# Chunk 0 of an attention and FFN kernel: plain q and k products, low parts written across partitions by VectorE, and a new decay table

## The chip, the core and the metric

One core of one Trainium2 chip. The metric is the device time in microseconds (us) of one execution of the kernel; the time before is the median of three runs.

## What is computed

A block of 16 sequences of 256 tokens, 256 wide. An attention layer without a softmax over the scores: three heads i with a common q, own k and v, a decay table, and a gate over the heads; then a residual and a normalisation; then a gated FFN (1024 wide) that keeps 2 of each 4 values, again with residual and normalisation.

```python
q = x @ Wq
gate = softmax(x @ Wg, axis=-1)
diff = pos[None, :] - pos[:, None]
for i in range(3):
    k, v = x @ Wk[i], x @ Wv[i]
    w = sigmoid(decay_logits[i]) ** maximum(diff - 1, 0) * (diff > 0)
    scores = einsum('btd,bsd->bts', q, k) * w
    blended += gate[..., i:i+1] * einsum('bts,bsd->btd', scores, v)
x = layernorm(x + blended @ Wo * out_scale)
h = silu(x @ w_gate) * (x @ w_up)
x = layernorm(x + keep_2_of_4(h) @ w_down)
```

## The kernel before

The kernel is written engine by engine: each of TensorE (PE), VectorE (DVE), ScalarE (ACT), GpSimd (POOL) and SyncE (SP, which issues most DMAs) has its own list of instructions in fixed order, and semaphores tie the lists together. The order is written out by hand.

The 16 sequences go in 8 chunks of two (512 tokens). Operands of the large products are split into a high and a low part (`_h`, `_l`), both 32-bit types: ACT copies the high part (`high`, L438), DVE or POOL subtracts it from the source (`low`, L685), and TensorE adds three products, high times high, low times high and high times low (`split_product`, L1066 to L1068).

For each chunk n: products give q and the three k (`qk`), v and gate logits (`v`), each with 64 columns per head. A scores product wants 128 rows: `qdup` holds q twice, in partitions 0 to 63 and 64 to 127, with high and low parts side by side, and `kst[i]` holds the high part of head i's k in one half of the partitions and the low part in the other. In chunks 1 to 7 SP's DMAs (`stack`) build them from the split results. Then, for each of two sequences and three heads (u = 0 to 5), `scores` on TensorE, `mask` on DVE (score times table, into one of two buffers `sw`), `retrieve` on TensorE (masked scores times v). `gate` multiplies with the gates, which POOL computes (`gate_softmax`); the blend of the heads is summed, split, transposed (`turn_blend`), multiplied with Wo (`project`), added to x and normalised to x1, and x1 is transposed (`x1T`) for the FFN: `gate_up` (eight groups of 12 products), the choice of 2 of 4 on DVE, and `down`.

In the main loop `turn(c)` weaves the FFN of chunk c with the attention of chunk c+1. Ahead of it stands the opening, which has nothing to weave with: the attention of chunk 0, the q, k and v products of chunk 1, and the splitting of all weights. `first_turn` is the turn of chunk 0 with chunk 1; `first_gate_up` is its first step on TensorE.

The opening of before avoids the stacking DMAs for chunk 0: `twice_high` and `twice_low` write Wq and Wk with every 64 columns doubled (`dup_h`, `dup_l`, which the profile shows as hs_h and hs_l), so four groups of six products (`first_part`) give q and each k in both partition halves at once; `part_high` and `part_low` then split them in place. One low part is computed per group. The scores of chunk 0 use two banks (ps_u) and two `sw` buffers in turn, each step waiting for the mask two steps earlier. `keep_awake` runs products of a buffer of zeros (`still`) that nobody reads, wherever TensorE would wait: 15 at the start, 4 and then 2 per step in the scores of chunk 0, 12 ahead of chunk 1's first scores.

The decay table `wmask` is 128 by 384 per head, each row a shifted window of one row of powers. POOL computes the powers (L281), SP writes them to DRAM in pieces of two values and then reads back the windows, 128 and 256 wide, in two DMAs (L224, L227).

Of the kernel before, what the change touches and what calls it, by code (L numbers as in the profile page):

```python
# [14 lines left out]
NK = 3  # L15
# [18 lines left out]
def seq_postln_kernel(nc, x, x_t, w_qk, w_vg, w_o, w_gu, w_down, columns, out):  # L34
# [5 lines left out]
    with ExitStack() as ctx:  # L40
# [6 lines left out]
        def sem(name):  # L47
# [4 lines left out]


# [24 lines left out]
        dpow = sb("dpow", [P, NK, NG], F32)  # L78
        zeros = sb("zeros", [NK, P], F32)
# [44 lines left out]
        dup_h, dup_l = (w[0][:].rearrange("p m t -> p (m t)")[:, 0:KT * 8 * D].rearrange("p (k c) -> p k c", k=KT)  # L124
                        for w in (hs_h, hs_l))
# [15 lines left out]
        small_in, powers_out, mask_in = (sem(n) for n in ("small_in", "powers_out", "mask_in"))  # L141
        still_set, ident_step, const_set = sem("still_set"), sem("ident_step"), sem("const_set")
        decay_ready, dpow_ready, scaled_wo = sem("decay_ready"), sem("dpow_ready"), sem("scaled_wo")
        whi, wlo, wlo_pool = sem("whi"), sem("wlo"), sem("wlo_pool")
        dup_hi, dup_lo = sem("dup_hi"), sem("dup_lo")
# [39 lines left out]
        def _(sp):  # L185
# [45 lines left out]
            sp.dma_start(wo_raw, w_o).then_inc(wo_in, 16)  # L231
            load_gate_up(sp, 0)
# [40 lines left out]
        def _(pool):  # L273
            pool.memset(zeros[:], 0.0).then_inc(const_set, 1)
            pool.memset(still[:], 0.0).then_inc(still_set, 1)
            pool.memset(ident[:], 0.0).then_inc(ident_step, 1)
            pool.memset(eul[:], EULER).then_inc(const_set, 1)
            pool.memset(minus1[:], -1.0).then_inc(const_set, 1)
            pool.memset(mhalf[:], -0.5).then_inc(const_set, 1)
            pool.wait_ge(decay_ready, 1)  # L280
            pool.tensor_tensor(dpow[:], decay[:].unsqueeze(2).to_broadcast([P, NK, NG]),  # L281
                               expo.unsqueeze(1).to_broadcast([P, NK, NG]), ALU.pow).then_inc(dpow_ready, 1)
# [3 lines left out]
            pool.wait_ge(const_set, 4)  # L286
# [21 lines left out]
            def first_blend(b):  # L308
                t = slice(2 * b, 2 * b + 2)
                pool.wait_ge(gated_done, b + 1)  # L310
                pool.tensor_tensor(bl[:, t], gated[:, t, 0, :], gated[:, t, 1, :], ALU.add).then_inc(bl_step, 1)
                pool.wait_ge(bl_step, 1)
                pool.tensor_tensor(bl[:, t], bl[:, t], gated[:, t, 2, :], ALU.add).then_inc(bl_first, 1)

            def blend(n):
                for b in range(CB):
                    t = slice(2 * b, 2 * b + 2)
                    pool.wait_ge(gated_done, n * CB + b + 1)
                    pool.tensor_tensor(bl[:, t], gated[:, t, 0, :], gated[:, t, 1, :], ALU.add).then_inc(bl_step, 1)  # L319
                    pool.wait_ge(bl_step, n * CB + b)  # L320
                    pool.tensor_tensor(bl[:, t], bl[:, t], gated[:, t, 2, :], ALU.add).then_inc(blended, 1)
# [37 lines left out]

            def first_norm(t):  # L360
                pool.wait_ge(rstd1_step, 2)
                pool.wait_ge(moment_step, NT + 1)
                pool.nop(nofuse=True)
                pool.tensor_scalar(x1[0][:, t], xin[0][:, t], nmean1[:, t:t + 1], rstd1[:, t:t + 1],
                                   ALU.add, ALU.mult).then_inc(x1_ready, 1)

            def low_gate_up(g, w, k):
                pool.wait_ge(whi, 4 + (g * 2 + w) * KT + k)
# [37 lines left out]
            for k in range(KT):  # L406
                low_gate_up(0, 0, k)
            first_blend(0)
            first_stats()
            first_norm(NT - 1)  # L410
# [25 lines left out]
        def _(act):  # L436
            def high(dst, src, signal):
                act.activation(dst, src, ACT.Copy).then_inc(signal, 1)  # L438

            act.dma_start(wqk_raw, w_qk).then_inc(wqk_in, 16)  # L440
            act.dma_start(wvg_raw, w_vg).then_inc(wvg_in, 16)
# [14 lines left out]
            def twice_high(k):  # L456
                raw_k = wqk_raw[:, k * 4 * D:(k + 1) * 4 * D].rearrange("p (i d) -> p i d", d=D)
                high(dup_h[:, k].rearrange("p (i r d) -> p i r d", r=2, d=D),
                     raw_k.unsqueeze(2).to_broadcast([P, 4, 2, D]), dup_hi)

            def part_high(i, bank):
                act.wait_ge(part_done, i + 1)
                high(kst[i - 1][:] if i else qdup[:, 0], bank[:], part_hi)
# [119 lines left out]
            def first_turn():  # L583
                silu(0, 0, 0)
                magnitude(0, 0, 0, False)
                down_high(1)
                xT_high(2)
                silu(0, 0, 1)
                magnitude(0, 0, 1, False)
# [54 lines left out]
            xT_high(0, (0,))  # L644
            act.wait_ge(wqk_in, 16)
            twice_high(0)
            xT_high(0, (1,))
            twice_high(1)
            act.wait_ge(wvg_in, 16)
            high(wvg_h[:].rearrange("p k d -> p (k d)"), wvg_raw, whi)  # L650
            part_high(0, ps_u[0])
            part_high(1, ps_u[1])
            v_copy(0, ps_y, (0,))
            v_copy(0, ps_y, (1,))
            part_high(2, ps_g[0])
            part_high(3, ps_g[1])
# [719 lines left out]
```

## Time and profile before

| | us |
|---|---|
| median of three runs (418.68 to 418.84) | 418.72 |
| the profiled execution's own time | 418.64 |
| its span in the profile | 416.7 |
| TensorE busy with products in that span | 404.6 (97%) |
| VectorE busy | 324.2 (78%) |
| ScalarE busy | 194.5 (47%) |
| POOL busy | 152.5 (37%) |

The busy times come from the page's first part. A product's record runs from its start to its modelled end and overlaps the next product's, so prices of products are taken here from one start to the next. The products of `keep_awake` count as busy time too. Times in the rows are from the start of the span.

### The profile page before, as it was taken

The page shows a single profiled execution, that of the slowest core. Times are in us where ns is not written, and L with a number is a line of the kernel's source. Part 1 is how long each engine was busy: PE and PEld are TensorE (multiplying, and loading weights), DVE is VectorE, ACT ScalarE, POOL GpSimd, SP SyncE. Part 2 cuts the span into 40 slices and gives each one's busy share as a digit, 9 for nine tenths or more (in the row PEclk, how much of TensorE's full clock was granted, in tenths as well). Part 3 has the DMA queues.
Part 4 walks back from the last instruction along what each step waited for, and adds up shares of the span by engine and source line. Part 5 has one row for each costly group of instructions (what it writes and reads, how often), then busy time and mean ns, then how long its engine had stood idle before and what let it go on. Part 6 is the DMA issues. An engine that isn't in the chain of part 4 may idle for free.

```text
span 416.7 us, 6684 instructions
## 1 busy us (share of the span) xinstructions
PE 404.6 (97%) x2532; PEld 356.6 (86%) x2535; DVE 324.2 (78%) x557; ACT 194.5 (47%) x400; POOL 152.5 (37%) x203
## 2 busy tenths in 40 slices
PE   6998999999999999999999999999999999989995
PEld 3787887889889898989988898898989898878895
DVE  2487479986879679696887869796797958777996
ACT  4536436451573508642383515835085424636542
POOL 2434722223361316505164224603264052625015
PEclk9999999999999999999999999999999999999999
DMA  3965030430008100270005400080003300010002
GB/s 103 325 242 127 2 102 1 114 115 2 0 2 217 61 0 2 50 230 1 2 0 133 146 2 0 2 227 2 2 1 75 102 2 1 2 50 0 2 0 102
DMA packets 19990, 26.53 MB, mean 64 GB/s; under 512 B 2163, under 2 KB 15478, under 8 KB 19958
## 3 DMA queue, kind: packets, MB, share of 16 engines
q1 hardware_dynamic: 19670, 25.64, 21.4%
q8 instruction: 20, 0.33, 0.3%
q10 hardware_dynamic: 288, 0.46, 0.3%
q14 instruction: 12, 0.10, 0.1%
HBM read 12.72 MB, written 4.20 MB: 41 GB/s over the span
## 4 chain that ended last, share of the span: by engine, by line
PE 89%; DVE 5%; ACT 2%; issue 1%; DMA 1%; POOL 1%; POOLq 0%; SPq 0%; DVEq 0%; ACTq 0%
PE ps_g L1066 8%; PE ps_g L1068 7%; PE ps_g L1067 7%; PE ps_u L1066 7%; PE ps_u L1068 7%; PE ps_u L1067 7%; PE ps_y L1199 6%; PE ps_y L1200 6%; PE ps_y L1201 6%; PE ps_a L1116 4%; PE ps_a L1134 3%; PE ps_a L1133 3%; PE ps_a L1068 2%; PE ps_a L1067 2%; PE ps_a L1066 2%; PE ps_a L1132 2%
## 5 line engine op out<-in xcount | busy, mean ns | idle before, releaser
L489 ACT ACTIVATE sil_all<-ps_g 128x512 f32<-128x512 f32 x64 | 37.9, 591 | 112.0 <-PE ps_g L1068 112.0
L785 DVE TENSOR_TENSOR h_all<-sil_all,ps_u 128x512 f32<-128x512 f32 x64 | 43.8, 684 | 31.1 <-PE ps_u L1068 24.4
L1199 PE MATMUL ps_y<-wd_h,hs_h 128*128 128x256 f32 x224 | 65.2, 291 | 0.5 <-DVE hs_l L685 0.5
L1200 PE MATMUL ps_y<-wd_l,hs_h 128*128 128x256 f32 x224 | 63.0, 281 | 0.0
L1201 PE MATMUL ps_y<-wd_h,hs_l 128*128 128x256 f32 x224 | 62.8, 280 | 0.0
L495 ACT ACTIVATE habs<-h_all 128x512 f32<-128x512 f32 x64 | 40.1, 626 | 32.4 <-DVE h_all L785 27.7
L1066 PE MATMUL ps_g<-x1T_h,wgu_h 128*128 128x512 f32 x128 | 51.7, 404 | 0.7 <-DVE x1T_l L685 0.7
L1066 PE MATMUL ps_u<-x1T_h,wgu_h 128*128 128x512 f32 x128 | 51.4, 402 | 0.0
L1068 PE MATMUL ps_g<-x1T_h,wgu_l 128*128 128x512 f32 x128 | 50.6, 395 | 0.0
L1068 PE MATMUL ps_u<-x1T_h,wgu_l 128*128 128x512 f32 x128 | 50.5, 395 | 0.0
L1067 PE MATMUL ps_g<-x1T_l,wgu_h 128*128 128x512 f32 x128 | 50.5, 394 | 0.0
L1067 PE MATMUL ps_u<-x1T_l,wgu_h 128*128 128x512 f32 x128 | 50.4, 394 | 0.0
L438 ACT ACTIVATE hs_h<-h_all 128x1024 fp32r<-128x1024 f32 (+1 forms) x34 | 34.2, 1009 | 22.3 <-DVE h_all L818 19.5
L1199 PEld LDWEIGHTS ps_y<-wd_h,hs_h 128*128 128x128 f32 x224 | 42.2, 189 | 1.4 <-issue 0.9
L1200 PEld LDWEIGHTS ps_y<-wd_l,hs_h 128*128 128x128 f32 x224 | 42.3, 189 | 0.5
L1201 PEld LDWEIGHTS ps_y<-wd_h,hs_l 128*128 128x128 f32 x224 | 42.1, 188 | 0.0
L685 DVE TENSOR_TENSOR hs_l<-h_all,hs_h 128x1024 fp32r<-128x1024 f32 (+1 forms) x32 | 36.2, 1153 | 0.2
L294 POOL TENSOR_TENSOR zexp<-v_sb,zmax 128x12 f32<-128x12 f32 x8 | 1.6, 206 | 91.4 <-DVE zmax L713 91.4
L319 POOL TENSOR_TENSOR bl<-gated 128x128 f32<-128x128 f32 x14 | 6.8, 489 | 68.6 <-DVE gated L726 68.6
L720 DVE TENSOR_TENSOR sw<-ps_a,wmask 128x384 f32<-128x384 f32 x36 | 20.0, 554 | 14.0 <-PE ps_a L1116 14.0
L1068 PEld LDWEIGHTS ps_u<-x1T_h,wgu_l 128*128 128x128 f32 x128 | 24.1, 188 | 5.7
L1068 PEld LDWEIGHTS ps_g<-x1T_h,wgu_l 128*128 128x128 f32 x128 | 24.1, 188 | 5.6
(212 smaller groups left out, 1028.7 us busy)
## 6 DMA issues: line engine op xcount, KB each, us to landing
xT_in<-in_x_t SPq DMA_DIRECT2D x16, 256.0 KB, 4.4
xin<-in_x SPq DMA_DIRECT2D x8, 512.0 KB, 5.2
qdup<-qk SPq DMA_DIRECT2D x14, 256.0 KB, 3.5
kst<-k SPq DMA_DIRECT2D x28, 128.0 KB, 2.7
out_y<-x SPq DMA_DIRECT2D x7, 512.0 KB, 3.5
h_all<-in_w_gu SPq DMA_DIRECT2D x4, 512.0 KB, 8.1
kst<-qk SPq DMA_DIRECT2D x14, 128.0 KB, 3.8
x<-in_w_down SPq DMA_DIRECT2D x1, 512.0 KB, 10.1
```

What stands on the lines that cost most here:

```text
L438: act.activation(dst, src, ACT.Copy).then_inc(signal, 1)
L489: act.activation(sil[m % 2], ps_g[m % 2][:], ACT.Silu).then_inc(sil_ready, 1)
L495: act.activation(habs[:, m], h[g][:, m], ACT.Abs).then_inc(abs_ready, 1)
L685: dve.tensor_tensor(dst, src, high_part.bitcast(F32), ALU.subtract).then_inc(signal, 1)
L720: dve.tensor_tensor(sw[u % 2][:], bank[:, 0:SC], wmask[:, u % NK, ::-1], ALU.mult).then_inc(masked, 1)
L785: dve.tensor_tensor(h[g][:, m], sil[m % 2], ps_u[m % 2][:], ALU.mult).then_inc(h_ready, 1)
L1066: pe.matmul(dst, wh, xh, start=first, stop=False)
L1067: pe.matmul(dst, wh, xl, start=False, stop=False)
L1068: return pe.matmul(dst, wl, xh, start=False, stop=last)
L1199: pe.matmul(dst, hs_h[g][:, m, cols], wd_h[:, g, j], start=opens, stop=False, skip_group_check=True)
L1200: pe.matmul(dst, hs_h[g][:, m, cols], wd_l[:, g, j], start=False, stop=False, skip_group_check=True)
L1201: mm = pe.matmul(dst, hs_l[g][:, m, cols], wd_h[:, g, j], start=False, stop=closes, skip_group_check=True)
```

## The change

- q and the three k of chunk 0 come from the plain weights in two groups of six products (`first_qk`), into ps_u[0] (q and k0) and ps_g[0] (k1 and k2), interleaved so that each product starts as its operand part is ready. ACT writes the high parts into the half of the stack where the result stands (`first_highs`, four pieces of 64 partitions); DVE writes the low parts into the other half (`first_lows`: one low part of q, three of the k) and copies q's two parts from partitions 0 to 63 to 64 to 127. Doubled weights go away; the plain Wq and Wk are split first.
- The powers are transposed on TensorE, copied by DVE and written to DRAM as nine rows of 128 values; three DMAs read back only the 256-wide windows, and ACT copies the 128-wide diagonal piece from them. SP reads the columns no more (ACT's queue does), loads the v weights, and issues the loads of chunk 1's x and of Wo ahead of the table's reads.
- Chunk 0's first four scores use four banks and four buffers (two of them in x1[1]) and wait for no mask; all `keep_awake` products but 10 at the start go.
- x is added to Wo's result by products with the identity (`add_x`) instead of by DVE; the statistics and the normalisation read the PSUM bank. The blend of chunk 0 is all on DVE; two of four tiles are normalised on ACT.
- Chunk 1's scores 0 and 1 move from ahead of `first_gate_up` to behind it, and with them the later steps of `first_turn` on TensorE and DVE shift by a place; `down_high(0)` moves into `first_turn` on ACT. Its load of Silu's table moves to the middle of the opening.

The diff, cut to its core:

```diff
-            sp.dma_start(cols[:], columns).then_inc(small_in, 16)
             load_xT(0)
-            sp.wait_ge(const_set, 1)
-            sp.dma_start(powers_dram[:, 0:P], zeros[:]).then_inc(powers_out, 16)
-            sp.wait_ge(dpow_ready, 1)
-            sp.dma_start(powers_dram[:, P:P + POW].rearrange("k (p j) -> p k j", p=P), dpow[:]).then_inc(powers_out, 16)
-            sp.wait_ge(powers_out, 32)
-            for part, width in ((slice(0, P), P), (slice(P, SC), T)):
-                sp.dma_start(wmask[:, :, part],
-                             bass.AP(tensor=powers_dram.tensor, offset=powers_dram.offset,
-                                     ap=[[1, P], [POW + P, NK], [1, width]])).then_inc(mask_in, 16)
+            sp.dma_start(wvg_raw, w_vg).then_inc(wvg_in, 16)
+            sp.wait_ge(power_rows_ready, 1)
+            sp.dma_start(powers_dram.rearrange("k (j p) -> (k j) p", p=P), power_rows[:]).then_inc(powers_out, 16)
             load_xT(1)
             sp.dma_start(wo_raw, w_o).then_inc(wo_in, 16)
+            sp.wait_ge(powers_out, 16)
+            for k in range(NK):
+                sp.dma_start(wmask[:, k, P:SC],
+                             bass.AP(tensor=powers_dram.tensor, offset=powers_dram.offset + k * (POW + P),
+                                     ap=[[1, P], [1, T]])).then_inc(mask_in[k], 16)
...
+            def first_highs():
+                act.wait_ge(part_done, 1)
+                high(kst[0][D:P], ps_u[0][D:P], part_hi)
+                high(qdup[0:D, 0], ps_u[0][0:D], part_hi)
+                act.wait_ge(part_done, 2)
+                high(kst[1][0:D], ps_g[0][0:D], part_hi)
+                high(kst[2][D:P], ps_g[0][D:P], part_hi)
...
+            def first_lows():
+                dve.wait_ge(part_hi, 1)
+                low(kst[0][0:D], ps_u[0][D:P], kst[0][D:P], part_lo)
+                dve.wait_ge(part_hi, 2)
+                low(qdup[0:D, 1], ps_u[0][0:D], qdup[0:D, 0], part_lo)
+                dve.tensor_copy(qdup[D:P, 0], qdup[0:D, 0].bitcast(F32)).then_inc(part_lo, 1)
+                dve.wait_ge(part_lo, 2)
+                dve.tensor_copy(qdup[D:P, 1], qdup[0:D, 1].bitcast(F32)).then_inc(part_lo, 1)
+                dve.wait_ge(part_hi, 3)
+                low(kst[1][D:P], ps_g[0][0:D], kst[1][0:D], part_lo)
+                dve.wait_ge(part_hi, 4)
+                low(kst[2][0:D], ps_g[0][D:P], kst[2][D:P], part_lo)
...
+            dve.wait_ge(whi, 1)
+            low(wqk_l[:].rearrange("p k d -> p (k d)"), wqk_raw, wqk_h[:].rearrange("p k d -> p (k d)"), wlo)
+            dve.wait_ge(powers_turned, 1)
+            dve.tensor_copy(power_rows[:], ps_a[0][0:NK * (NG + 1), 0:P]).then_inc(power_rows_ready, 1)
+            xT_low(0)
...
             pe.wait_ge(still_set, 1)
-            keep_awake(15, ps_y[0])
-            pe.wait_ge(dup_lo, KT)
-            first_part(0, ps_u[0])
-            first_part(1, ps_u[1])
-            pe.wait_ge(wlo, 1)
-            v(0, ps_y, (0,))
-            scores(0, 0, ps_u[0], 2)
-            v(0, ps_y, (1,))
-            first_part(2, ps_g[0])
-            first_part(3, ps_g[1])
-            pe.wait_ge(v_ready, PAIRS)
-            keep_awake(4, ps_y[0])
-            scores(0, 1, ps_u[1], 2)
-            for u in range(HEADS):
+            keep_awake(10, ps_y[0])
+            pe.wait_ge(ident_step, 2)
+            pe.wait_ge(dpow_ready, 1)
+            pe.transpose(ps_a[0][0:NK * (NG + 1), 0:P], dpow[:].rearrange("p k j -> p (k j)"),
+                         ident[:]).then_inc(powers_turned, 1)
+            first_qk()
+            pe.wait_ge(wlo, 2)
+            v(0, ps_y)
+            for u, bank in enumerate((ps_u[1], ps_g[1], ps_u[0], ps_g[0])):
+                scores(0, u, bank)
+            retrieve(0, 0, ps_a[1], False)
+            scores(0, 4, ps_y[0])
+            retrieve(0, 1, ps_a[1], False)
+            scores(0, 5, ps_y[1])
+            for u in range(2, HEADS):
                 retrieve(0, u, ps_a[1 - u // NK], False)
-                keep_awake(2, ps_y[0])
-                if u + 2 < HEADS:
-                    scores(0, u + 2, ps_u[u % 2], 2)
...
+            add_x(ps_u)
             turn_blend(0)
+            pe.wait_ge(xT_lo, 2 * KT)
+            qk_part(1, ps_g[0], 0, 0)
+            pe.wait_ge(wlo, 3)
+            project(0, ps_u, False)
+            qk_part(1, ps_g[0], 0, 1)
             qk(1, ps_g, (1,), False)
-            pe.wait_ge(wlo, 3)
-            project(0, ps_u)
             v(1, ps_y)
-            pe.wait_ge(qk_lo, 1)
-            keep_awake(12, ps_g[0])
-            scores(1, 0, ps_y[0], 2)
             for k in range(KT):
                 x1T(0, k, False)
-            pe.wait_ge(v_ready, 2 * PAIRS)
-            scores(1, 1, ps_y[1], 2)
             pe.wait_ge(wlo, 3 + 2)
```

On TensorE, chunk 0's scores and what stands between them. Before (`L1295` is `keep_awake`, `L1116` scores, `L1132` to `L1134` retrieve):

```order
L1295 MATMUL ps_y<-still 128x512 x3
L1116 MATMUL ps_u<-qdup,kst 128x256 [waits part_lo]
L1116 MATMUL ps_u<-qdup,kst 128x256
L1116 MATMUL ps_u<-qdup,kst 128x128 x2
L1132 MATMUL ps_a<-v_sb,sw 128x64 [waits v_ready,masked]
L1133 MATMUL ps_a<-v_sb,sw 128x64
L1134 MATMUL ps_a<-v_sb,sw 128x64
L1295 MATMUL ps_y<-still 128x512 x2
L1116 MATMUL ps_u<-qdup,kst 128x256 [waits masked,part_lo]
```

And now (`L1115` scores, `L1131` to `L1133` retrieve):

```order
L1115 MATMUL ps_g<-qdup,kst 128x256 [waits part_lo]
L1115 MATMUL ps_g<-qdup,kst 128x256
L1115 MATMUL ps_g<-qdup,kst 128x128 x2
L1131 MATMUL ps_a<-v_sb,sw 128x64 [waits v_ready,masked]
L1132 MATMUL ps_a<-v_sb,sw 128x64
L1133 MATMUL ps_a<-v_sb,sw 128x64
L1115 MATMUL ps_y<-qdup,kst 128x256 [waits v_ready,part_lo]
L1115 MATMUL ps_y<-qdup,kst 128x256
L1115 MATMUL ps_y<-qdup,kst 128x128 x2
```

Four groups of scores now stand ahead of the first retrieve, no scores product waits for a mask, and no product of zeros stands between them.

SP's queue at the start, before:

```order
L219 DMA cols<-in_columns 128x6
L191 DMA xT_in<-in_x_t 128x2x256 x2
L222 DMA decay_powers<-zeros 3x128 [waits const_set]
L224 DMA decay_powers<-dpow 128x3x2 [waits dpow_ready]
L227 DMA wmask<-decay_powers 128x3x128 [waits powers_out]
L227 DMA wmask<-decay_powers 128x3x256
L191 DMA xT_in<-in_x_t 128x2x256 x2
L231 DMA sil_all<-in_w_o 128x256
```

And now:

```order
L192 DMA xT_in<-in_x_t 128x2x256 x2
L221 DMA hi_p<-in_w_vg 128x392
L223 DMA decay_powers<-power_rows 9x128 [waits power_rows_ready]
L192 DMA xT_in<-in_x_t 128x2x256 x2
L225 DMA sil_all<-in_w_o 128x256
L228 DMA wmask<-decay_powers 128x256 [waits powers_out]
L228 DMA wmask<-decay_powers 128x256 x2
```

Chunk 1's x and Wo are now issued between the write of the powers and the reads of the table.

VectorE in `first_turn`, before, from the third `times_up` (L785):

```order
L785 TENSOR_TENSOR h_all<-sil_all,ps_u 128x512 [waits u_done,sil_ready]
L720 TENSOR_TENSOR sw<-ps_y,wmask 128x384 [waits av_done,s_done]
L685 TENSOR_TENSOR wd_l<-x_2,wd_h 128x1024 [waits wd_hi]
L685 TENSOR_TENSOR wd_l<-xT_in,wd_h 128x1024 [waits wd_hi]
L785 TENSOR_TENSOR h_all<-sil_all,ps_u 128x512 [waits u_done,sil_ready]
L726 TENSOR_TENSOR gated<-ps_a,gates 128x384 [waits gates_ready,av_done]
```

And now (L781 is `times_up`):

```order
L781 TENSOR_TENSOR h_all<-sil_all,ps_u 128x512 [waits u_done,sil_ready]
L713 TENSOR_TENSOR sw<-ps_y,wmask 128x384 [waits av_done,s_done]
L726 TENSOR_TENSOR gated<-ps_a,gates 128x384 [waits gates_ready,av_done]
L713 TENSOR_TENSOR sw<-ps_y,wmask 128x384 [waits av_done,s_done]
L679 TENSOR_TENSOR wd_l<-x_2,wd_h 128x1024 [waits wd_hi]
L781 TENSOR_TENSOR h_all<-sil_all,ps_u 128x512 [waits u_done,sil_ready]
L679 TENSOR_TENSOR wd_l<-xT_in,wd_h 128x1024 [waits wd_hi]
L726 TENSOR_TENSOR gated<-ps_a,gates 128x384 [waits gates_ready,av_done]
```

The second low part of w_down now stands between the last `times_up` of the group and chunk 1's last `gate`.

## Rows read from the trace of the kernel before

**Rows 1.** the page, the span in 40 slices: granted TensorE clock in tenths
```profile
PEclk9999999999999999999999999999999999999999
```

**Rows 2.** PE (TensorE) timeline, 26 to 41 us: start, length, line, operands, [idle before]
```profile
26.23 0.33 PE L1132 MATMUL ps_a<-v_sb,sw 128*128 128x64 f32 x2
...
29.31 0.63 PE L1139 MATMUL ps_a<-ident,blhl 128*128 128x128 f32 x4 [0.47 <-DVE blhl L685]
...
32.10 0.25 PE L1066 MATMUL ps_y<-wvg_h,xT_h 128*128 128x196 f32 x1
...
34.99 2.54 PE L1295 MATMUL ps_g<-still 128*128 128x512 bf16 x11
37.17 0.76 PE L1116 MATMUL ps_y<-qdup,kst 128*128 128x256 f32 x4
38.27 1.09 PE L1072 MATMUL ps_a<-ident,x 128*128 128x128 f32 x8 [0.33 <-DVE x L749]
...
39.11 0.65 PE L1116 MATMUL ps_y<-qdup,kst 128*128 128x256 f32 x4
40.43 0.47 PE L1066 MATMUL ps_g<-x1T_h,wgu_h 128*128 128x512 f32 x1 [0.66 <-DVE x1T_l L685]
```

**Rows 3.** PE timeline, at the end of the first turn
```profile
73.43 0.36 PE L1199 MATMUL ps_y<-wd_h,hs_h 128*128 128x256 f32 x1 [0.45 <-DVE hs_l L685]
```

**Rows 4.** TensorE, timeline, 1.4 to 19.4 us
```profile
1.43 4.78 PE L1295 MATMUL ps_y<-still 128*128 128x512 bf16 x15 [1.43 <-POOL still L275]
8.24 0.50 PE L1066 MATMUL ps_u<-xT_h,hs_h 128*128 128x512 f32 x1 [2.03 <-DVE hs_l L685]
...
11.14 0.25 PE L1066 MATMUL ps_y<-wvg_h,xT_h 128*128 128x196 f32 x1
...
18.11 0.76 PE L1116 MATMUL ps_u<-qdup,kst 128*128 128x256 f32 x4
...
19.37 0.59 PE L1295 MATMUL ps_y<-still 128*128 128x512 bf16 x2
```

**Rows 5.** VectorE (DVE), timeline, 5 to 17 us
```profile
5.69 0.69 DVE L685 TENSOR_TENSOR xT_l<-xT_in,xT_h 128x512 fp32r<-128x512 f32 x1 [5.69 <-ACT xT_h L438]
...
14.45 0.56 DVE L720 TENSOR_TENSOR sw<-ps_u,wmask 128x384 f32<-128x384 f32 x1 [1.79 <-DMA wmask<-decay_powers]
...
16.56 0.36 DVE L1015 TENSOR_SCALAR sil_all<-sil_all,cols 128x256 f32<-128x256 f32 x1 [1.07 <-DMA sil_all<-in_w_o]
```

**Rows 6.** POOL, timeline, 3 to 20 us
```profile
3.52 1.34 POOL L281 TENSOR_TENSOR dpow<-decay,cols 128x6 f32<-128x6 f32 x1 [1.88 <-ACT decay L445]
...
15.65 0.21 POOL L294 TENSOR_TENSOR zexp<-v_sb,zmax 128x12 f32<-128x12 f32 x1 [10.53 <-DVE zmax L713]
...
19.95 0.20 POOL L305 TENSOR_TENSOR gates<-zexp,zsum 128x12 f32<-128x12 f32 x1
```

**Rows 7.** SP (SyncE) queue, timeline, 4 to 31 us: DMA issues
```profile
4.89 0.38 SPq L224 DMA_DIRECT2D decay_powers<-dpow  x1
8.83 0.89 SPq L227 DMA_DIRECT2D wmask<-decay_powers  x2
...
30.29 1.17 SPq L195 DMA_DIRECT2D qdup<-qk  x2
```

**Rows 8.** DMA issues, 0 to 60 us: KB each, us from issue to landing
```profile
wmask<-decay_powers SPq DMA_DIRECT2D x1, 384.0 KB, 5.2
...
wmask<-decay_powers SPq DMA_DIRECT2D x1, 192.0 KB, 4.1
...
cols<-in_columns SPq DMA_DIRECT2D x1, 3.0 KB, 2.5
```

**Rows 9.** VectorE, timeline, 27 to 34 us
```profile
27.04 0.56 DVE L726 TENSOR_TENSOR gated<-ps_a,gates 128x384 f32<-128x384 f32 x1 [0.56 <-PE ps_a L1134]
...
33.17 0.74 DVE L736 BATCH_NORM_STATS2 moments<-xin 128x6 f32<-128x256 f32 x2
```

**Rows 10.** VectorE timeline, in the first turn
```profile
54.01 1.22 DVE L685 TENSOR_TENSOR wd_l<-x,wd_h 128x1024 fp32r<-128x1024 f32 x1
```

More of the change, by code:

```diff
@@ L306, in gate_softmax @@
                                    ALU.mult).then_inc(gates_ready, 1)
[L308 to L313, printed above, removed]
             def blend(n):
@@ L405, in _ @@
             gate_softmax(0)
-            for k in range(KT):
-                low_gate_up(0, 0, k)
-            first_blend(0)
+            low_gate_up(0, 0, 0)
+            pool.wait_ge(wlo, 3 + 2)
+            low_gate_up(0, 0, 1)
             first_stats()
-            first_norm(NT - 1)
             gate_softmax(1)
@@ L1017, in _ @@
[L1017 to L1022 removed]
+            xT_low(1, (0,))
             gate(0, 0)
[L1024 to L1026 removed]
             xT_low(1, (1,))
[L1028 to L1029 removed]
@@ L1041, in _ @@
-            first_moments(0)
-            first_moments(1)
-            first_residual(2)
-            first_residual(3)
-            first_moments(2)
-            first_moments(3)
-            first_mean()
-            first_norm(range(NT - 1))
+            for t in range(NT):
+                first_moments(t)
+            first_mean()
+            qk_low(1, 0, ps_g)
+            first_norm((2, 3))
+            qk_low(1, 1, ps_g)
+            x1T_low(0)
             gate_max(1)
-            mask(1, 0, ps_y[0])
@@ L1051, in _ @@
-            x1T_low(0)
-            mask(1, 1, ps_y[1])
             first_turn()
@@ L1111, in scores @@
                     pe.wait_ge(stacked_12, n * 64)
-                if u >= behind:
+                if n > 0 and u >= behind:
                     pe.wait_ge(masked, n * HEADS + u + 1 - behind)
@@ L1243, in first_turn @@
                 first_gate_up(0, False)
-                retrieve(1, 0, ps_a[1], False)
-                scores(1, 2, ps_y[0], 2)
+                pe.wait_ge(v_ready, 2 * PAIRS)
+                scores(1, 0, ps_y[0], 2)
+                scores(1, 1, ps_y[1], 2)
                 gate_up(0, 0, 1, False)
-                for u in (1, 2):
+                for u in (0, 1):
                     retrieve(1, u, ps_a[1], False)
@@ L1250, in first_turn @@
                 gate_up(0, 0, 2)
+                retrieve(1, 2, ps_a[1], False)
+                scores(1, 4, ps_y[0], 2)
                 retrieve(1, 3, ps_a[0], False)
                 scores(1, 5, ps_y[1], 2)
+                gate_up(0, 0, 3)
                 retrieve(1, 4, ps_a[0], False)
-                gate_up(0, 0, 3)
                 retrieve(1, 5, ps_a[0], False)
@@ L1291, in last_turn_end, with qk_part, add_x @@
                             down(c, 1, m, False, True, (t,))
+            def qk_part(n, bank, m, k):
+                cols = slice(m * P, (m + 1) * P)
+                mm = split_product(bank[:], (wqk_h[:, k, cols], wqk_l[:, k, cols]), (xT_h[:, k], xT_l[:, k]),
+                                   k == 0, k == KT - 1)
+                if k == KT - 1:
+                    mm.then_inc(qk_done, 1)
+            def add_x(banks):
+                for t in range(NT):
+                    pe.matmul(banks[t // 2][:, (t % 2) * V:(t % 2 + 1) * V], ident[:], xin[0][:, t],
+                              start=t % 2 == 0, stop=False, skip_group_check=True)
             def keep_awake(count, bank):
```

230 lines of the change are left out of this document (111 added, 119 removed).

## Prediction

> **What bounds the kernel now.** The page's busy times come first: TensorE is busy for 97% of the span, so only its idle time, its filler products or a shorter way to its first useful work can give anything. The granted clock is full in all 40 slices [rows 1]. Then the timeline of TensorE: the FFN of chunk 0 begins at 40.43 us [rows 2], and from there to the end of the span, 416.7 - 40.43 = 376.3 us, TensorE runs almost without a gap; the one wait that matters below is 0.45 us for VectorE at 73.43 [rows 3]. Ahead of 40.43 it looks as busy, but a part is `keep_awake`: 15 products at the start [rows 4] and 12 at 34.99 (11 are in the record) while it waits to start chunk 1's scores at 37.17 [rows 2]. The opening is thus a chain through all engines: x and weights land, are split, give q and k, wait for the decay table, go through six masks, then gate, blend, normalise. Nearly everything the change does shortens or reorders that chain. I follow it with the new instructions at the old prices, and then ask what the rest, 376.3 us, gains or loses.
>
> **From the start to the scores.** Before, the first real product starts at 8.24, behind four low parts on VectorE that began at 5.69, (8.24 - 5.69) / 4 = 0.64 us each in a row, 0.69 alone [rows 4, 5]. Now ACT splits the plain weights, then x, and the first product needs only two high parts. ACT had x's first half split by 5.69 [rows 5]; its load now leads SP's queue, but the weights are split ahead of it, so I put the first product at 5.5. The twelve products of the old first two groups took 11.14 - 8.24 = 2.9 us, 0.24 each [rows 4]; the new twelve replace all 24 of the four old groups. With the low part of x's second half ready at about 7.15, the first bank closes at 7.85 and the second at 8.5. The 24 products for v, which took at most 34.99 - 32.10 = 2.9 us with a short wait [rows 2], I put at 2.7: they end at about 11.2.
>
> VectorE takes ACT's first high part at 8.55 and does four low parts and two copies. A low part of 512 columns costs 0.69, or 0.64 in a row [rows 5]. Writing to other partitions than it reads, and a copy from 64 partitions to the other 64, are not in the trace. For the copy the upper bound is a low part, 0.69; the lower is the one-source operation on 256 columns, 0.36 [rows 5]. I take 0.65, nearest to the row with the same 512 columns: 8.55 + 6 x 0.65 + 0.15 for the maximum over the gates = 12.6. The Trainium skill (VectorE: DVE Perf Modes, "The perf-mode tier table") lets a 32-bit copy within SBUF run at two columns a cycle where a subtraction of two tensors runs at one; from its cycle counts I estimate 0.42 a copy, which would bring 12.6 to 12.1. The row at hand, 0.36 for 256 columns, does not show such a rate, and the next step waits for the table anyway.
>
> **The table.** The powers are ready at 3.52 + 1.34 = 4.86 [rows 6]. Transposing and VectorE's copy, behind the low part of the weights, bring the write to 5.85. The old write took 8.83 - 4.89 = 3.94 us to land [rows 7], in 384 pieces of two values; the new one has nine pieces. Lower bound: the small load of 3 KB, 2.5 us [rows 8]. I take 2.5, the nearer by its few pieces. So SP issues the first window at about 8.4, having issued chunk 1's x and Wo meanwhile. The old windows landed 4.1 us (192 KB) and 5.2 us (384 KB) after issue [rows 8]; the mask waited 1.79 us for the second [rows 5]. Each new one has 128 KB, but 640 KB stand ahead in the queue. I take 4.1: 12.5, plus ACT's copy of the diagonal, 0.3: the first mask starts at 12.85 against 14.45 [rows 5]. The bounds move that to 12.6 (VectorE) and 15.3.
>
> **Masks to blend.** A mask is 0.55 [rows 5]; the first retrieve starts at 13.4. Scores and retrieve together take 19.37 - 18.11 = 1.26 us [rows 4], about half each. Left are six retrieves and two scores, 5.0 us: the last retrieve ends at 18.4, where the old last one started at 26.23 [rows 2]. That is where the four banks, the missing waits and the missing filler show. The gates take 19.95 + 0.20 - 15.65 = 4.5 us on POOL [rows 6] and come at about 17.4, just when the first `gate` wants them. VectorE is now late: behind its last mask (16.45) stand Wo's scaling (0.36), two low parts of x (1.2), a gate (0.56 [rows 9]), a blend of two additions and Wo's low part (1.0 by their columns), 3.1 us. So the last gate starts at 19.6 against 27.04 [rows 9], a gain of 7.4. From there to the transposed blend took 29.31 - 27.04 = 2.27 [rows 2, 9] and takes the same: 21.85.
>
> **Blend to FFN.** Before, 8.96 us passed from 29.31 to the transposes of x1 at 38.27 [rows 2]. Now TensorE has blend 0.65, three products of q 0.7, Wo 0.95, nine products of q and k 2.1, v 2.7, together 7.1 us: 28.95. The other way, the first statistics at 23.9 plus the old 38.27 - 33.17 = 5.1 [rows 2, 9], gives 29.0; the two tie. From x1's transposes to the FFN the old 40.43 - 38.27 = 2.16 [rows 2]: 31.1, a gain of 9.3 us. `add_x`, eight passes of at most 0.24 [rows 4], lies in TensorE's wait for VectorE between 18.4 and 21.85; if that cover went, it would cost up to 1.9.
>
> **Given back in the first turn.** (1) Chunk 1's scores 0 and 1 move behind the FFN's start: two groups, 0.55 each, +1.1. (2) The second waits for the stacks. The old first scores started 37.17 - 30.29 = 6.9 us after SP issued the first copy [rows 2, 7], the second 39.11 - 30.29 = 8.8 after it, an upper bound. q's low part is now done at about 26.6; the first stacks are there at 33.6, before the scores at 31.1 + 12 x 0.24 = 33.9, the others by 35.5 at the latest, where 34.5 is wanted: between 0 and 1.0, I take 0.65. (3) The second low part of w_down, 1.22 us [rows 10], slips in ahead of the last `gate`, on the path that already ends in the 0.45 us wait [rows 3]; TensorE comes there 0.6 to 0.8 later itself by a moved retrieve, so I add 0.45 (0 to 1.2). Together +2.2. Later turns have the same order as before: nothing.
>
> **Sum.** -9.3 + 2.2 = -7.1 us against the profiled execution's 418.64 us (0.08 under the median, which changes nothing): **411.5 us**. Its own range by the small bounds, copies 0.36 to 0.69, first-turn waits 0 to 2.2, is 410.2 to 412.8.
>
> **Rivals.**
> - *The table is late* (0.15). Write 3.94 and window 5.2 us: the first mask at 15.3, +2.4 all the way, 413.9. For it: the queue ahead of the windows; against: few, larger pieces.
> - *The first turn gives less back* (0.12). Stacks in time, VectorE absorbs its 1.22, copies short: 1.9 less, 409.6. For it: VectorE had gaps in that turn.
> - *The clock falls in the gap before the blend* (0.08). The filler is gone there. If so, the 7.1 us of products from blend to x1 start at the lower level; I price it at +3.2: 414.7. Against: behind the old gap of 2.03 us products came every 0.24 us [rows 4], and `add_x` cuts the new gap to some 1.6 us. The Trainium skill (TensorE: Matmul & The Clock Gate, "Why this matters for your kernels") warns of idle gaps between bursts of products, which return the engine to its lower level, and so speaks against dropping the filler; the trace of before, with a full clock throughout, cannot show it.
> - *Slower than before* (0.03): the clock stays at its lower level, 1.2 instead of 2.4 GHz, through the whole opening, because one or two gaps keep it there. Some 19 us of products lie on the path; 4 of them would hide in waits, so +15, about 426. It decides from 7.1 us of path work at half speed. For it: the first 15 products came only every 4.78 / 15 = 0.32 us against 0.24 later [rows 4]. Against: from 5.5 to 18.4 the new order is dense.
>
> **Chances and range.** The forecast 0.62, the rivals as given. A measurement of this kernel can tell about 0.2%, 0.84 us, from no change. Only the last rival is slower: faster 0.96, within it 0.01, slower 0.03. The range runs from 409.2 to 414.2: the forecast, the late table and the cheap first turn lie in it; both clock cases and the tails, some 0.15, are out.
>
> **What would show it.** Right: first product near 5.5, first mask near 12.9, last gate near 19.6, FFN start near 31, a wait of about half a microsecond ahead of chunk 1's second scores, and about 1 us at the first `down`. Wrong: masks waiting for the table beyond 14; products of 512 columns every 0.4 us instead of 0.24 after 18; an FFN start before 29; or a second turn that does not keep the first's lead.

## The result, and the profile after

The changed kernel takes **412.0 us** (median of four executions, 411.48 to 412.39) where the kernel before, on the same chip, takes 418.78: ratio 0.9837, interval 0.9822 to 0.9852. The forecast was 411.5, from 409.2 to 414.2. The profiled execution took 412.39 us with a span of 409.8; the spans of the four are 409.7 to 410.3, and the rest of an execution's time, what lies around the span, differs from one to the next (1.75 to 2.59 us here), so stages are compared in spans: 416.7 before, 409.8 after, -6.9.

The timeline of TensorE in the changed kernel (start, duration, engine, line, tiles, and in brackets the idle time before and what ended it; `low` is now L679, `high` L426):

```profile
6.17 0.47 PE L1076 MATMUL ps_u<-xT_h,wqk_h 128*128 128x512 f32 x1 [0.69 <-ACT xT_h L426]
...
18.73 1.99 PE L1306 MATMUL ps_u<-xin,ident 128*128 128x256 f32 x8
22.74 0.66 PE L1138 MATMUL ps_a<-ident,blhl 128*128 128x128 f32 x4 [2.02 <-DVE blhl L679]
...
29.96 1.04 PE L1057 MATMUL ps_a<-ident,x 128*128 128x128 f32 x8
32.07 0.47 PE L1051 MATMUL ps_g<-x1T_h,wgu_h 128*128 128x512 f32 x1 [1.07 <-DVE x1T_l L679]
...
34.94 1.03 PE L1115 MATMUL ps_y<-qdup,kst 128*128 128x256 f32 x8
...
66.55 0.36 PE L1200 MATMUL ps_y<-wd_h,hs_h 128*128 128x256 f32 x1 [0.85 <-DVE hs_l L679]
```

These answer to [rows 2 to 4]. The FFN starts at 32.07 instead of 40.43, 8.36 us earlier. Chunk 1's scores stand behind that start, 34.94, all eight products with no wait: 0.87 us from their start to the next product's (1.03 is the record, which overlaps that product). The first `down` product is at 66.55 instead of 73.43, so from the FFN's start to it 34.48 us pass instead of 33.00: 1.48 are given back. From there to the end it is 409.8 - 66.55 = 343.25 after and 416.7 - 73.43 = 343.27 before: the later turns change nothing.

VectorE in the same execution, from the low parts to the last gate, and POOL beside it:

```profile
9.18 0.69 DVE L679 TENSOR_TENSOR kst<-ps_u,kst 64x512 fp32r<-64x512 f32 x1 [1.08 <-ACT kst L426]
9.90 0.68 DVE L679 TENSOR_TENSOR qdup<-ps_u,qdup 64x512 fp32r<-64x512 f32 x1
10.62 0.42 DVE L696 CAST qdup<-qdup 64x512 fp32r<-64x512 f32 x1
10.96 0.41 DVE L698 CAST qdup<-qdup 64x512 fp32r<-64x512 f32 x1
...
12.93 0.56 DVE L720 TENSOR_TENSOR sw<-ps_u,wmask 128x384 f32<-128x384 f32 x1
...
16.24 0.56 DVE L720 TENSOR_TENSOR sw<-ps_y,wmask 128x384 f32<-128x384 f32 x1 [0.57 <-PE ps_y L1115]
...
16.98 0.69 DVE L679 TENSOR_TENSOR xT_l<-xT_in,xT_h 128x512 fp32r<-128x512 f32 x1
17.83 0.56 DVE L726 TENSOR_TENSOR gated<-ps_a,gates 128x384 f32<-128x384 f32 x1 [0.17 <-POOL gates L305]
18.30 1.49 DVE L679 TENSOR_TENSOR xT_l<-xT_in,xT_h 128x512 fp32r<-128x512 f32 x1
19.72 0.28 DVE L750 TENSOR_TENSOR bl<-gated 128x128 f32<-128x128 f32 x1
...
20.58 0.55 DVE L726 TENSOR_TENSOR gated<-ps_a,gates 128x384 f32<-128x384 f32 x1
```
```profile
17.26 0.46 POOL L305 TENSOR_TENSOR gates<-zexp,zsum 128x12 f32<-128x12 f32 x1
17.97 1.28 POOL L358 TENSOR_TENSOR wgu_l<-h_all,wgu_h 128x512 fp32r<-128x512 f32 x1 [0.25 <-ACT wgu_h L426]
```

Writing into the other half of the partitions costs a low part nothing: k's, which crosses, takes 0.69, and q's, which stays in its half, 0.68, as in [rows 5]. The two copies take 0.42 and 0.41. The first mask starts at 12.93; the last, at 16.24, waited 0.57 for TensorE's scores. Then comes one row that is out of line: the low part of x at 18.30 takes 1.49 us, where the same operation took 0.69 at 16.98. POOL's subtraction runs from 17.97 to 19.25, and VectorE's ends 0.54 behind that. The gate at 17.83, which also overlaps it but reads one operand from PSUM, keeps its 0.56. The last gate starts at 20.58, 2.75 us behind the first.

### The profile page after: what moved, and what is told of

The parts are those of the page before. It is cut to its first block, busy times and chain, and to the rows that moved or that the text cites. A ratio compares the mean times of both kernels' runs of the same rounds, so it can differ in the third digit from the quotient of the medians.

```text
span 409.8 us, 6614 instructions
## 1 busy us (share of the span) xinstructions
PE 397.4 (97%) x2499; PEld 351.5 (86%) x2499; DVE 322.7 (79%) x555; ACT 195.1 (48%) x403; POOL 150.3 (37%) x202
## 4 chain that ended last, share of the span: by engine, by line
PE 86%; DVE 7%; POOL 2%; issue 2%; ACT 1%; DMA 1%; POOLq 0%; ACTq 0%; DVEq 0%
PE ps_g L1051 7%; PE ps_g L1052 7%; PE ps_g L1053 7%; PE ps_u L1051 7%; PE ps_u L1053 7%; PE ps_u L1052 7%; PE ps_y L1200 6%; PE ps_y L1202 6%; PE ps_y L1201 6%; PE ps_a L1115 4%; PE ps_a L1052 2%; PE ps_a L1053 2%; PE ps_a L1051 2%; PE ps_a L1132 2%; PE ps_a L1133 2%; PE ps_a L1057 2%
## 5 line engine op out<-in xcount | busy, mean ns | idle before, releaser
L781 DVE TENSOR_TENSOR h_all<-sil_all,ps_u 128x512 f32<-128x512 f32 x64 | 43.8, 684 | 31.4 <-PE ps_u L1053 26.7
L426 ACT ACTIVATE hs_h<-h_all 128x1024 fp32r<-128x1024 f32 (+1 forms) x34 | 34.2, 1009 | 22.2 <-DVE h_all L814 19.4
L679 DVE TENSOR_TENSOR hs_l<-h_all,hs_h 128x1024 fp32r<-128x1024 f32 (+1 forms) x32 | 36.5, 1161 | 0.2
```

The source lines that it names most:

```text
L679: dve.tensor_tensor(dst, src, high_part.bitcast(F32), ALU.subtract).then_inc(signal, 1)
L781: dve.tensor_tensor(h[g][:, m], sil[m % 2], ps_u[m % 2][:], ALU.mult).then_inc(h_ready, 1)
```

## The experiments

The ratios are against the kernel before, measured beside each run (418.84 to 419.0; in the result 418.78). Differences from the change are of medians against its 412.0, unless spans are named, and so carry 0.1 to 0.2 us from that.

**Who delays the last gate?** Two edits, one to each of the two instructions that met.

```diff
# x_low_later (VectorE)
             gate(0, 0)
-            xT_low(1, (1,))
             first_blend(0)
...
             bl_low(0)
+            xT_low(1, (1,))
# pool_later (POOL)
             gate_softmax(0)
-            low_gate_up(0, 0, 0)
             pool.wait_ge(wlo, 3 + 2)
+            low_gate_up(0, 0, 0)
             low_gate_up(0, 0, 1)
```

> The changed kernel with the low part of chunk 1's second half of x moved on VectorE from ahead of the first blend to behind the blend's low part. In the changed kernel it took 1.49 us at 18.30, beside a POOL instruction at 17.97, and stood on the way to the last gate. If that is why the FFN starts at 32.1 and not at 31.1: last gate near 19.3 instead of 20.6, FFN start near 30.9, time 1.0 to 1.3 us under the changed kernel (about 410.8). Rival, it was covered by another wait (Wo's high part or the last retrieve): less than 0.3 us.

> The changed kernel with POOL's first low part of the gate weights moved behind VectorE's wait, next to its second. If VectorE's 1.49 us low part is long because POOL works beside it: 0.69 us, last gate near 19.8, FFN start 0.5 to 0.8 earlier unless POOL's statistics come late, time 0.4 to 0.8 under the changed kernel. Rival, the length comes from elsewhere (the DMAs that write beside it): it stays at 1.3 to 1.5 and the time does not move.

With VectorE's part moved: 411.59 us, ratio 0.9825 (0.9811 to 0.9838), only 0.4 off. With POOL's moved: 411.06, ratio 0.9813 (0.98 to 0.9827), 0.9 off and a little more than expected. VectorE and POOL in the first of them, then VectorE in the second:

```profile
18.34 0.55 DVE L726 TENSOR_TENSOR gated<-ps_a,gates 128x384 f32<-128x384 f32 x1
18.92 1.26 DVE L750 TENSOR_TENSOR bl<-gated 128x128 f32<-128x128 f32 x1
...
20.75 0.55 DVE L726 TENSOR_TENSOR gated<-ps_a,gates 128x384 f32<-128x384 f32 x1
```
```profile
18.75 1.28 POOL L358 TENSOR_TENSOR wgu_l<-h_all,wgu_h 128x512 fp32r<-128x512 f32 x1 [0.88 <-ACT wgu_h L426]
```
```profile
18.08 0.56 DVE L726 TENSOR_TENSOR gated<-ps_a,gates 128x384 f32<-128x384 f32 x1 [0.17 <-POOL gates L305]
18.56 0.68 DVE L679 TENSOR_TENSOR xT_l<-xT_in,xT_h 128x512 fp32r<-128x512 f32 x1
19.16 0.28 DVE L750 TENSOR_TENSOR bl<-gated 128x128 f32<-128x128 f32 x1
...
20.02 0.55 DVE L726 TENSOR_TENSOR gated<-ps_a,gates 128x384 f32<-128x384 f32 x1
```

My first theory, that the low part is too much work on the path, fell. When it is away, the next operation with both operands in SBUF, an addition that takes 0.28, takes 1.26 in its place, and ends 0.15 behind POOL's. The last gate comes 2.41 us behind the first, instead of 2.75, and the first itself was late in this execution, 18.34 instead of 17.83, because the third window of the table was. With POOL's instruction away, the low part is back at 0.68 and the distance is 1.94. So it is the meeting that costs, some 0.8 us, not either instruction. The other runs below agree: the two gates are 1.92 us apart in two_banks and 1.93 in doubled_again, where POOL's subtraction is over before the first of them, and 2.98 to 3.02 in scores_ahead, gap_filled, table_first and low_down_back, where it lies between them. The Trainium skill (SBUF — State Buffer, "Who interferes with whom") states such a rule: a VectorE instruction with two SBUF inputs and a GpSimd instruction that reads SBUF exclude each other, and the one that starts second waits for the whole of the first. These rows agree: 1.49 beside 0.69, 1.26 beside 0.28, and the gate with its PSUM operand unharmed. It goes both ways: in low_down_back VectorE's low part was first, at 18.03, and kept its 0.68, and POOL's subtraction, from 18.16, took 1.69 instead of 1.28. The trace of the kernel before had it in its opening, in two rows that the prediction left out, VectorE's and POOL's:

```profile
21.29 1.21 DVE L685 TENSOR_TENSOR wqk_l<-hi_p,wqk_h 128x512 fp32r<-128x512 f32 x1
```
```profile
20.67 2.96 POOL L369 TENSOR_TENSOR wgu_l<-h_all,wgu_h 128x512 fp32r<-128x512 f32 x2 [0.52 <-ACT wgu_h L438]
```

**What is given back at the first `down`.** In the first turn, VectorE's second low part of w_down goes back ahead of `times_up`, as it stood before.

```diff
# low_down_back (VectorE)
                 low_down(0)
-                times_up(0, 0, 3)
                 low_down(1)
+                times_up(0, 0, 3)
```

> The changed kernel with the second low part of w_down back ahead of the last times_up of the group on VectorE, as before the change. If its new place is what made the wait at the first down product grow from 0.45 to 0.85: the wait falls back to about 0.45, time 0.4 under the changed kernel. Rival, TensorE's later place or POOL's blend makes it: no change, within 0.1.

The median is 412.6 (411.09 to 414.0), ratio 0.9855 (0.9832 to 0.9877), so by its time alone it tells nothing: the spans of its five executions are 409.3 and 409.5 at a mean clock of 0.998, and 410.8 to 411.6 at 0.995. In the profiled one (409.3) the wait at the first `down` is 0.38 instead of 0.85. To see whether that counts, it was put together with the POOL edit:

> GpSimd's first low part behind VectorE's blend, and the low part of the second half of the down weights ahead of the last gate-up products' work on VectorE, together. Alone, the first took the last gate from 2.75 us behind the first one to 1.94 us, and the second took the wait at the first down product from 0.85 to 0.38 us. They stand at different places of the chain, so by my theory they add: the first gate-up product at about 31.5 us, a wait of about 0.4 us at the first down product, span 408.7, time 410.4 to 410.8, and the fastest kernel of the study. Rival: the second trades its wait for another in the next turn, and the time is that of the first alone, 411.0 to 411.2.

Measured: **410.57** (410.2 to 410.87), ratio 0.9798 (0.9785 to 0.9812), with its spans 408.4 to 408.9. TensorE in it:

```profile
31.26 0.47 PE L1051 MATMUL ps_g<-x1T_h,wgu_h 128*128 128x512 f32 x1 [1.07 <-DVE x1T_l L679]
...
65.22 0.36 PE L1200 MATMUL ps_y<-wd_h,hs_h 128*128 128x256 f32 x1 [0.37 <-DVE hs_l L679]
```

The FFN starts 0.81 us earlier than in the change, and from there to the first `down` it takes 0.52 less, 0.48 of it the wait: together 1.33 of the 1.4 by which the span is shorter than the change's. The two add, and this version beats both kernels.

**The table.** SP reads the table's windows ahead of chunk 1's x and Wo.

```diff
# table_first (SP)
-            load_xT(1)
-            sp.dma_start(wo_raw, w_o).then_inc(wo_in, 16)
             sp.wait_ge(powers_out, 16)
...
+            load_xT(1)
+            sp.dma_start(wo_raw, w_o).then_inc(wo_in, 16)
```

> The changed kernel with the table's reads issued ahead of chunk 1's x and Wo, as in the order of before. If the table is no longer a bound (VectorE is free at 12.9, the table's second window 0.4 later): windows land up to 1 us earlier, the second mask moves by at most 0.2, time within 0.3 of the changed kernel. Rival, the table holds the masks: 0.5 to 1.0 us faster.

411.64 (411.44 to 414.09), ratio 0.984 (0.9819 to 0.9862): no difference, as expected. All three copies of the diagonal then run in a row from 12.19, and no mask waits for them; but the last mask starts at 16.14 as against 16.24, since it waits for TensorE's scores, and the meeting of VectorE and POOL is there as well (the addition that takes 0.28 takes 1.37).

**The clock in the gap ahead of the blend.** In the change's profile the granted clock is 1.00 through the opening, behind the gap of 2.02 us too. Eight idle products were put into it.

```diff
# gap_filled (TensorE)
             add_x(ps_u)
+            keep_awake(8, ps_y[0])
             turn_blend(0)
```

> The changed kernel with eight idle products put behind the eight products that add x, in the 2.02 us in which TensorE waits for the blend. In its profiled execution the clock stayed at 1.00 behind that gap; in two other orders it fell to 0.50 behind gaps of 2.13 and 2.81 us. Theory: the change stands near the fall, and some of its timed executions have it (412.06 and 412.39 beside 411.48); with the gap filled the median is 411.3 to 411.8 and the spread of the executions is under 0.6 us. Rival: the clock doesn't fall in this place in any execution, the spread has another source, and the median stays at 411.9 to 412.2 with a spread as before; the products then cost nothing, since about 8 x 0.21 = 1.7 us fit into 2.02 us.

412.71 (412.15 to 413.8), ratio 0.9852 (0.9836 to 0.9867): not better, so the theory fell. The filler itself cost nothing in the profiled execution: the blend still waits 0.41 for VectorE behind it, and from the last gate to the FFN's start it is 33.38 - 21.89 = 11.49 us as in the change (32.07 - 20.58). What was late in the profiled execution was the table:

```profile
14.26 0.56 DVE L720 TENSOR_TENSOR sw<-ps_g,wmask 128x384 f32<-128x384 f32 x1 [0.47 <-ACT wmask L426]
16.17 0.56 DVE L720 TENSOR_TENSOR x<-ps_u,wmask 128x384 f32<-128x384 f32 x1 [1.35 <-ACT wmask L426]
...
19.36 1.75 DVE L679 TENSOR_TENSOR xT_l<-xT_in,xT_h 128x512 fp32r<-128x512 f32 x1
```

ACT's third copy waited for its window until 15.83, in the change until 13.81. That puts the first gate 1.07 later (18.90), the meeting with POOL takes 0.24 more than in the change, the FFN starts 1.31 later, and the span is 1.3 longer. In other kernels with the same opening the third copy started at 14.50 (both_moves, whose first gate is at 17.83 as in the change) and 15.25 (x_low_later). So the landing of the windows differs from execution to execution, up to 14.50 it was covered, and a later one goes through to the FFN: the rival of the late table, in part of the executions. That it makes the whole difference of the medians is not shown.

**What the clock can cost.** The kernel before was run without its filler in the middle.

```diff
# before_no_filler (TensorE, the kernel before)
-            keep_awake(4, ps_y[0])
             scores(0, 1, ps_u[1], 2)
...
-                keep_awake(2, ps_y[0])
...
-            keep_awake(12, ps_g[0])
             scores(1, 0, ps_y[0], 2)
```

> The kernel before without keep_awake but for the 15 products at the start (those feed nothing). If most of the gain were only the missing filler: 3 us or more faster than before. My theory, the chain and not the filler set the pace: between 0.5 and 1.5 us faster, by the filler that stood behind a mask already done. Rival, the clock needs the filler: products of 512 columns come every 0.4 us somewhere after 18 us, slower by 1 to 3 us.

420.26 (418.52 to 424.69 in 12 executions), ratio 1.0052 (1.0027 to 1.0076): my theory fell and the rival held. The windows of the profiled execution (start and end, length, then busy time of PE, PE's weight load, VectorE, ScalarE and POOL, granted clock, DMA share and GB/s):

```profile
18.00:20.00 2.00, 1.32 (x10) 1.21 (x10) 1.16 (x3) 2.00 (x5) 1.77 (x4) 1.00 1.05 386
20.00:22.00 2.00, 1.85 (x9) 1.85 (x10) 0.89 (x3) 2.00 (x5) 1.71 (x4) 0.57 1.04 406
22.00:24.00 2.00, 2.00 (x12) 2.00 (x11) 1.12 (x2) 0.22 (x1) 1.70 (x2) 0.50 1.02 399
...
34.00:36.00 2.00, 2.00 (x14) 1.77 (x13) 1.53 (x4) 1.87 (x4) 0.00 (x0) 1.00 0.32 68
```

At 20 us, among scores with short waits between them (0.61 us ahead of 18.25, 0.58 ahead of 20.15), the clock falls to its lower level, 1.2 GHz, and stays there to 34 us; the FFN starts at 44.33 instead of 40.43. The executions differ as their mean clock does: a span of 416.6 at 0.996, 422.7 at 0.973. The filler that the change drops was worth something in the old order.

**Parts of the change undone.** Three kernels, each the change with one part taken back: the doubled weights for chunk 0's q and k (`doubled_again`, with the old four groups, the low parts between the masks); two banks and two buffers for chunk 0's scores (`two_banks`); chunk 1's scores ahead of the FFN (`scores_ahead`, where ACT also copies chunk 1's v ahead of x1's high parts).

```diff
# doubled_again (TensorE; ACT, VectorE as before)
-            first_qk()
-            pe.wait_ge(wlo, 2)
+            pe.wait_ge(dup_lo, KT)
+            first_part(0, ps_u[0])
+            first_part(1, ps_u[1])
...
+            first_part(2, ps_g[0])
+            first_part(3, ps_g[1])
# two_banks (TensorE; VectorE's masks likewise)
+            two = (ps_u[1], ps_g[1])
+            scores(0, 0, two[0])
+            scores(0, 1, two[1])
+            for u in range(HEADS):
                 retrieve(0, u, ps_a[1 - u // NK], False)
+                if u + 2 < HEADS:
+                    scores(0, u + 2, two[u % 2])
# scores_ahead (TensorE)
             v(1, ps_y)
+            scores(1, 0, ps_y[0], 2)
             for k in range(KT):
                 x1T(0, k, False)
+            pe.wait_ge(v_ready, 2 * PAIRS)
+            scores(1, 1, ps_y[1], 2)
```

> The changed kernel with chunk 0's q and k made again from doubled weights in four groups (24 products), all else as changed. If the plain products with low parts written across partitions carry the gain: second score group some 4 us later, last gate 3 to 4 us later, time 3 to 4.5 us over the changed kernel (415 to 416.5). Rival, the gain is in the banks, the order and the filler: under 1.5 us over.

> The changed kernel with chunk 0's scores again in two banks and two buffers, each waiting for the retrieve two steps back. If four banks and buffers matter: last retrieve 1 to 1.5 us later, VectorE's masks end up to 3 us later, time 1.0 to 2.5 us over the changed kernel. Rival, the chain is held by the gates or by VectorE's later work: under 0.4.

> The changed kernel with chunk 1's scores 0 and 1 ahead of the FFN's start again, at the old places around x1's transposes. The first copies of the stacks land near 34.4, so x1's transposes would wait for them from 30.0 on: FFN start near 37, less the 1.0 us of scores in the turn, time 3.5 to 4.5 us over the changed kernel. Rival, the copies are there much earlier and the move gave nothing: within 0.5.

They took 418.71 (ratio 1.0004, 0.9995 to 1.0014), 415.35 (0.9916, 0.9903 to 0.9929) and 417.81 (0.9972, 0.996 to 0.9985): 6.7, 3.35 and 5.8 us above the change, each more than expected. In each the clock had fallen. The waits of TensorE ahead of it, of doubled_again, two_banks and scores_ahead in turn:

```profile
8.00 0.63 PE L1068 MATMUL ps_u<-xT_h,hs_h 128*128 128x512 f32 x1 [2.53 <-DVE hs_l L689]
```
```profile
24.86 0.66 PE L1136 MATMUL ps_a<-ident,blhl 128*128 128x128 f32 x4 [2.81 <-DVE blhl L679]
```
```profile
23.52 1.11 PE L1138 MATMUL ps_a<-ident,blhl 128*128 128x128 f32 x4 [2.13 <-DVE blhl L679]
...
35.30 1.08 PE L1115 MATMUL ps_y<-qdup,kst 128*128 128x256 f32 x4 [3.14 <-DMA kst<-qk]
```

And the windows behind them, in the same turn, and last the change's own behind its 2.02 (columns as above):

```profile
8.00:10.00 2.00, 2.00 (x5) 1.62 (x6) 0.43 (x1) 0.00 (x0) 0.00 (x0) 0.55 0.89 279
10.00:12.00 2.00, 2.00 (x7) 1.54 (x7) 0.57 (x1) 0.60 (x1) 0.00 (x0) 0.59 1.12 211
```
```profile
26.00:28.00 2.00, 1.97 (x9) 1.73 (x9) 0.48 (x3) 1.19 (x3) 1.29 (x1) 0.51 0.14 45
```
```profile
24.00:26.00 2.00, 2.00 (x8) 1.67 (x8) 0.67 (x2) 1.33 (x3) 1.25 (x1) 0.50 0.89 307
...
36.00:38.00 2.00, 2.00 (x12) 2.00 (x11) 0.07 (x1) 0.60 (x1) 0.00 (x0) 0.50 0.31 66
```
```profile
22.00:26.00 4.00, 3.18 (x19) 2.59 (x20) 2.70 (x7) 1.87 (x4) 1.29 (x1) 1.00 0.95 332
```

In doubled_again five products of 512 columns start in the first 2 us, one every 0.43, where the change has one every 0.23 to 0.24. In scores_ahead the first group of chunk 1's scores waited 3.14 us for its stack; that wait is the price that the move behind the FFN's start avoids, though the slow clock ahead of it has a share: SP issued the first copies at 29.55, in the change at 27.52. The clock at 0.50 from 34 to 40 us comes on top, and how the 5.8 divide is not shown.

To part the clock from the chain, the first two were run again with eleven idle products in the gap (`keep_awake(11, ps_y[0])` ahead of `first_part(0, ps_u[0])`, and behind `add_x`).

> The kernel with the doubled weights put back into the new opening, with eleven idle products more in the 2.53 us ahead of its first product, in which TensorE had nothing. Without them its clock stood at 0.55 and 0.59 from 8 to 12 us and the time was 418.7. Theory: of the 6.7 us that the doubled weights cost, about 2 us are the clock: ten products of 0.43 us instead of 0.23 us; the time is 416.3 to 417.3, and what is left, 4.3 to 5.3 us, is VectorE's chain. Rival: the chain behind VectorE sets the time of the scores anyway, the products at half clock were hidden, and the time stays within 0.4 of 418.7.

> Chunk 0's scores in two banks and two buffers, with eleven idle products in the gap ahead of the blend's transposes. Without them TensorE was idle for 2.81 us there and its clock then stood at 0.51 to 0.64 from 26 to 30 us, with the time at 415.35, 3.35 us above the change. Theory: half of that is the clock, 4 us at about 0.57, which is 1.7 us; the time is 413.3 to 414.0 and what the four banks and buffers are worth by themselves is 1.3 to 2.0 us. Rival: the low clock was hidden behind VectorE, and the time stays within 0.4 of 415.35.

417.25 (416.95 to 417.91), ratio 0.9959 (0.9945 to 0.9973), with the clock at 1.00 from 4 to 36 us: 1.46 of the 6.7 were the clock, and 5.25 are left for the longer chain from the products over ScalarE's high parts to VectorE's low parts, which puts the FFN's start at 37.93 instead of 32.07. 414.09 (413.25 to 418.34), ratio 0.9915 (0.9874 to 0.9956): in the profiled execution the clock holds and the FFN starts at 34.36 instead of 35.61, 1.25 earlier; so of 3.35 about 1.3 were the clock and about 2 are left. Two of its five executions took over 418 at a mean clock of 0.987 and 0.991, so its median is less sure than that of the first. What is left is not the price of that part alone in either: both orders escape the meeting with POOL, which the change pays with 0.8, and in both profiled executions with two banks the third window was late (15.25 and 15.49). Nor do the three parts add up: 5.25, 2 and 5.8 are more than the 6.9 of the whole change. The new way of the table, `add_x` and the normalisation shared with ACT were not undone; what each is worth is not shown.

## Why the prediction was right, and where its steps missed

- **The sum.** -7.1 was forecast, -6.9 is what the spans show. It came out through two misses of opposite sign: the opening gained 8.36, not 9.3, and the first turn gives back 1.48, not 2.2. That they nearly cancel is luck.
- **The first product** came at 6.17 instead of 5.5. ACT waited for the weights to land until 4.88 and then split x; I had no term for that landing. The copies made up for most of it: 0.42 and 0.41 instead of my 0.65. The Trainium skill (VectorE: DVE Perf Modes, "The perf-mode tier table") had given the estimate of 0.42 that I set aside, and the trace agrees with it.
- **The table and the masks**: 12.93 for the first mask, forecast 12.85; the last retrieve, 17.99 to 18.66, forecast to end at 18.4. Right, in this execution; gap_filled shows one in which the third window cost 1.35.
- **The last gate**, 20.58 instead of 19.6: this is the step that failed. I summed VectorE's list at undisturbed prices, 3.1 us behind the last mask, and put nothing for GpSimd beside it. 0.8 of the miss is the meeting with POOL. VectorE came out of its masks 0.27 late (16.72 instead of 16.45), as the last one waited for TensorE's scores, and then waited 0.17 for the gates, whose last operation on POOL took 0.46 beside VectorE's low part where [rows 6] have 0.20. The rest of the list was 0.3 cheaper than summed. Everything behind is late by about the same amount: the blend's transposes 22.74 (21.85), x1's transposes 29.96 (28.95), the FFN 32.07 (31.1), so the prices from the last gate on were right: 11.49 against 31.1 - 19.6 = 11.5.
- **Given back**: the scores 0.87 (forecast 1.1), the wait at the first `down` 0.40 longer (0.45), the stacks 0 (0.65), and 0.2 in small pieces that no term had. The scores came at 34.94, 1.0 later than the 33.9 forecast, and the stacks were there.
- **The rivals.** The late table exists, as a spread between executions. Of the cheap first turn two parts came, the stacks in time and the short copies; the third did not, VectorE's low part of w_down lengthened the wait. The clock did not fall in the change's gap, which was 2.02 us and not the 1.6 reckoned with, and did in scores_ahead behind 2.13; the price for a fall, 3.2, was more than twice the 1.3 that it took in two_banks. Slower than before did not come; how near it lay, doubled_again shows, at 1.0004: without the plain products the rest of the change gains nothing, and 0.4% with the clock held (doubled_stills).

## What to carry to other kernels

An instruction's price from a quiet stretch holds only as long as no instruction that holds it up runs beside it: when a change moves VectorE's list, look at which GpSimd instruction it will now lie beside, and read the trace for the same operation at two durations. An opening that waits on a chain is worth shortening at its head, where a wait can also pull TensorE's clock down for what follows; so a part of the change must be priced together with the gap that it leaves. Where the runs of a kernel scatter, compare spans, mean clocks and the landmarks of the profiled runs before reading a median.

## What the runs showed of the hardware

- A VectorE subtraction of 128x512 with both operands in SBUF took 1.49 us instead of 0.69 beside a GpSimd subtraction of 1.28 us; an addition of 128x128 took 1.26 instead of 0.28. Where VectorE's was first, the GpSimd subtraction took 1.69 (low_down_back).
- TensorE's clock fell to 0.50 behind one gap of 2.13 us and kept 1.00 behind one of 2.02 us in a near copy of the same order; and it fell among waits of about 0.6 us in before_no_filler, where products were sparse. The Trainium skill (TensorE: Matmul & The Clock Gate, "Why this matters for your kernels") warns of idle gaps between bursts; the rows agree in kind, and show that several short waits can do it too.
- A copy from partitions 0 to 63 to partitions 64 to 127, 512 columns of 32 bits, took 0.42 us on VectorE, and a subtraction that writes to the other half took no longer than one that doesn't (0.69 and 0.68).

Not tried: both_moves with the table's reads ahead, which by the rows of the one profiled execution of table_first might take the late windows away.
